# Masking, subtraction of row maxima and exponents in the last stage of a two-layer graph attention kernel: GpSimd's part is spread over TensorE and VectorE

## The edit

All 22 pieces get their mask from TensorE's seventh matmul, and GpSimd's additions of masks are gone. The subtractions for blocks 1, 3 and 5 move from GpSimd to VectorE. ScalarE takes block 1's two exponents before the last two evictions rather than after them, and VectorE's and TensorE's orders in the stage are rearranged to fit. GpSimd keeps one small selection on a column.

```diff
--- before.py
+++ after.py
@@ -230,7 +230,6 @@
 
         first_half, second_half = ([(h, t, min(t + n, T)) for t in range(0, T, n)] for h, n in enumerate(PER_BANK))
         SCORES = first_half[:-1] + second_half[:1] + first_half[-1:] + second_half[1:]
-        POOL_MASKED = range(0, len(SCORES) - 2, 2)
         FIRST_END = SCORES.index(first_half[-1])
         NORM_AT, TURN_AT = 7, 10
         assert TURN_AT < FIRST_END and FIRST_END % 2 == 1
@@ -347,31 +346,9 @@
                 load_adj(k)
                 if k % CPS == 3 and k >= 2 * CPS and UT * (k // CPS - 2) < OT:
                     keep_own(k // CPS - 2)
-            def less_biggest(e):
-
-                h, a, z = EXPS[e]
-                pool.wait_ge(bc_ok, h + 1)
-                for n, (h2, a2, z2) in enumerate(SCORES):
-
-                    if h2 == h and a2 < z and a < z2:
-                        pool.wait_ge(*((masked_ok, n // 2 + 1) if n in POOL_MASKED else (raw_ok, n + 1)))
-                nc.gpsimd.tensor_tensor(sc[h][:, a:z], sc[h][:, a:z], off[h].unsqueeze(1).broadcast_to([P, z - a, WIDTH[h]]), ALU.add).then_inc(odd_sub_ok, 1)
-
-
-            pool.wait_ge(mask1_ok, OWN_CHUNKS)
-            for n, (h, a, z) in enumerate(SCORES):
-                if n in POOL_MASKED:
-                    c = slice(*HALVES[h])
-                    pool.wait_ge(raw_ok, n + 1)
-                    nc.gpsimd.tensor_tensor(sc[h][:, a:z], sc[h][:, a:z], mask1[:, a:z, c], ALU.add).then_inc(masked_ok, 1)
-                if n == FIRST_END + 3:
-                    less_biggest(1)
-
             pool.wait_ge(raw_ok, len(SCORES))
             nc.gpsimd.affine_select(out=nodes_raw[:, T - 1:T], in_=nodes_raw[:, T - 1:T], compare_op=ALU.is_gt,
                                     fill=LOWEST, base=N - (T - 1) * P, pattern=[[0, 1]], channel_multiplier=-1).then_inc(z_masked, 1)
-            less_biggest(3)
-            less_biggest(5)
 
         @block.scalar
         def _(act):
@@ -524,7 +501,7 @@
             def exponent_high(e):
 
                 h, a, z = EXPS[e]
-                act.wait_ge((sub_ok, odd_sub_ok)[e % 2], e // 2 + 1)
+                act.wait_ge(sub_ok, e + 1)
                 nc.scalar.activation(p_hl[:, 0, a:z, HALVES[h][0]:HALVES[h][1]], sc[h][:, a:z], ACT.Exp, bias=lnp_hi, scale=l1scale).then_inc(p_hi, 1)
 
             def exponent(e):
@@ -561,11 +538,12 @@
                 if n == FIRST_END + 4:
                     exponent_high(0)
                     exponent(0)
-            exponent_high(1)
-            exponent(1)
+                if n == FIRST_END + 6:
+                    exponent_high(1)
+                    exponent(1)
             exponent_high(2)
+            exponent(2)
             maxima_in(1)
-            exponent(2)
             for e in range(3, 6):
                 exponent_high(e)
                 exponent(e)
@@ -953,7 +931,7 @@
             def biggest(n):
 
                 h, a, z = SCORES[n]
-                vec.wait_ge(*((masked_ok, n // 2 + 1) if n in POOL_MASKED else (raw_ok, n + 1)))
+                vec.wait_ge(raw_ok, n + 1)
                 top = runmax[h][:, 0:z - a]
                 if a == 0:
                     v.tensor_copy(top, sc[h][:, a:z]).then_inc(mx_ok, 1)
@@ -1002,13 +980,15 @@
             biggest(FIRST_END + 1)
             negate(0)
             biggest(FIRST_END + 2)
+            biggest(FIRST_END + 3)
             less_biggest(0)
-            biggest(FIRST_END + 3)
             biggest(FIRST_END + 4)
+            less_biggest(1)
+            biggest(FIRST_END + 5)
+            exp_low(0)
             less_biggest(2)
-            exp_low(0)
-            biggest(FIRST_END + 5)
             biggest(FIRST_END + 6)
+            exp_low(1)
             biggest(FIRST_END + 7)
             biggest(FIRST_END + 8)
             assert FIRST_END + 8 == len(SCORES) - 1
@@ -1017,13 +997,14 @@
             vec.wait_ge(z_masked, 1)
             step(v.tensor_reduce(zmax, nodes_raw, X, ALU.max))
             v.nop().then_inc(zmax_in, 1)
+            less_biggest(3)
             negate(1)
 
             vec.wait_ge(negm_ok, 2)
             free(v.tensor_scalar(keep[:, :], negm[:, :], 0.5 * MASKED, None, ALU.is_lt))
-            exp_low(1)
+            exp_low(2)
             less_biggest(4)
-            exp_low(2)
+            less_biggest(5)
             vec.wait_ge(z_mm, 1)
             step(v.tensor_reduce(zmax_all, tr[0][:, 2 * P:3 * P], X, ALU.max))
             v.tensor_scalar(zmax_all, zmax_all, -1.0, unsc[:, G_ND:G_ND + 1], ALU.mult, ALU.mult).then_inc(zneg_ok, 1)
@@ -1261,9 +1242,7 @@
                     psum = SC_BANKS[n % 4][:, (t - a) * w:(t - a + 1) * w]
                     hs, qs = turned(t), [[qt[:, q, k, first:first + w] for k in range(KC)] for q in range(2)]
                     nc.tensor.matmul(psum, hs[0][0], qs[0][0], start=True, stop=False)
-                    if n not in POOL_MASKED:
-
-                        nc.tensor.matmul(psum[:, 0:WIDTH[h]], ident_bf[:, :], mask1[:, t, first:end], start=False, stop=False)
+                    nc.tensor.matmul(psum[:, 0:WIDTH[h]], ident_bf[:, :], mask1[:, t, first:end], start=False, stop=False)
                     nc.tensor.matmul(psum, hs[0][0], qs[1][0], start=False, stop=False)
                     nc.tensor.matmul(psum, hs[1][0], qs[0][0], start=False, stop=False)
                     nc.tensor.matmul(psum, hs[0][1], qs[0][1], start=False, stop=False)
@@ -1346,12 +1325,12 @@
             both(0, 0)
             both(0, 1)
             both(1, 0)
+            both(1, 1)
             max_turn(1)
             max_spread(1)
             pe.wait_ge(zmax_in, 1)
             nc.tensor.transpose(tr[0][:, 2 * P:3 * P], zmax.broadcast_to([P, P]), ident[:, :]).then_inc(z_mm, 1)
             both(2, 0)
-            both(1, 1)
             both(3, 0)
             both(2, 1)
             for i in range(2):
```

## The computation

```python
def _L1_gnn_ref(x, adj, weight, bias, node_w, edge_w):
    NEG_BIG = -9000000000000000.0
    node_att = jax.nn.softmax(x @ node_w, axis=0)
    h = x @ edge_w
    e = h @ h.T
    e = jnp.where(adj > 0, e, NEG_BIG)
    edge_att = jax.nn.softmax(e, axis=1)
    combined_att = node_att * edge_att
    support = x @ weight
    output = adj * combined_att @ support
    return output + bias
h = jnp.maximum(_layernorm(x, axis=-1), 0.0)
x = x + _L0_gnn_ref(h, adj, adj, ...)
h = jnp.maximum(_layernorm(x, axis=-1), 0.0)
x = x + _L1_gnn_ref(h, adj, ...)
```

## Where the time went without the edit

| what | value |
|---|---|
| median time, 3 runs | 475.37 us |
| time of the profiled execution, and its span | 474.17 us, 472.4 us |
| busy over the span: PE, DVE, ACT, POOL | 93%, 92%, 73%, 17% |
| busy 425 to 430 us: PE, DVE, ACT, POOL | 4.09, 4.90, 4.59, 4.90 us |
| busy 430 to 435 us: PE, DVE, ACT, POOL | 0.00, 5.00, 3.60, 5.00 us |
| busy 435 to 440 us: PE, DVE, ACT, POOL | 3.27, 4.65, 0.00, 0.33 us |
| granted TensorE clock, 420 to 430, 430 to 435, 435 to 440, 440 us on | 1.00, 0.79, 0.53, 1.00 |
| one matmul with the mask, 161 columns wide at most, in the chain of waits (L1266) | 0.07 us |
| last eviction of scores (L558) starts | 428.03 us |
| ScalarE idle before it takes in the second half's maxima (L539, 441.76 us) | 7.92 us |

### Its profile

One profiled execution on the slowest core, in us unless ns is written; L12 is line 12 of the kernel. 1 busy time (PEld: TensorE's weight loads), 2 busy tenths in 40 slices (PEclk: granted clock), 3 DMA queues, 4 the chain that ended last, 5 costly groups with the idle time before them and its releaser, 6 DMA issues.

```text
span 472.4 us, 10599 instructions; the slowest of 8 cores (468.7 to 472.4 us)
## 1 busy us (share of the span) xinstructions
PE 439.4 (93%) x4059; PEld 366.4 (78%) x4059; DVE 436.2 (92%) x1098; ACT 345.2 (73%) x661; POOL 80.0 (17%) x118
## 2 busy tenths in 40 slices
PE   8797999978999999999999999999999999983797
PEld 8644666857888887888888888888888888983575
DVE  2889979998999999999999999999999987989984
ACT  1243669885998889798979797979797935646570
POOL 1135400101212110001110101010101001448200
PEclk9989999998999999999999999999999999998899
DMA  7927300543466563647474747464747015700001
GB/s 176 285 44 104 71 3 0 75 73 48 70 98 95 78 114 77 91 91 104 73 122 72 109 76 114 69 120 62 130 62 129 1 46 141 185 13 1 2 0 37
DMA packets 31443, 38.48 MB, mean 81 GB/s; under 512 B 1920, under 2 KB 22304, under 8 KB 31392
## 3 DMA queue, kind: packets, MB, share of 16 engines
q0 software_dynamic: 9360, 22.16, 32.6%
q1 hardware_dynamic: 21264, 14.69, 11.1%
q10 hardware_dynamic: 768, 0.95, 0.9%
HBM read 56.11 MB, written 3.83 MB: 127 GB/s over the span
## 4 chain that ended last, share of the span: by engine, by line
DVE 52%; ACT 25%; PE 12%; issue 7%; DMA 3%; POOL 0%; SPq 0%; ACTq 0%; DVEq 0%; POOLq 0%
DVE work L830 14%; DVE work L712 10%; ACT work L445 8%; ACT work L453 8%; PE acc L226 5%; PE acc L1317 4%; DMA work<-in_x 3%; DVE mix L869 2%; ACT hrow L391 2%; DVE work L962 2%; DVE work L984 2%; ACT ht L400 2%; DVE hparts L706 2%; DVE stats L893 2%; DVE mix L855 2%
## 5 line engine op out<-in xcount | busy, mean ns | idle before, releaser
L1191 PE MATMUL acc<-yv,work 128*128 128x258 f16 x1352 | 170.8, 273 | 6.2 <-DVE mix L869 6.2
L1203 PE MATMUL acc<-yv,work 128*128 128x257 f16 x1352 | 170.8, 274 | 1.5 <-DVE work L712 1.4
L830 DVE SCALAR_TENSOR_TENSOR work<-work,kgcol 128x256 f32<-128x256 f32 x338 | 155.3, 468 | 0.0
L1191 PEld LDWEIGHTS acc<-yv,work 128*128 128x128 f16 x1352 | 130.2, 97 | 26.8 <-DVE mix L869 8.3
L1203 PEld LDWEIGHTS acc<-yv,work 128*128 128x128 f16 x1352 | 131.6, 98 | 20.7 <-DVE work L712 2.3
L445 ACT ACTIVATE work<-work,bcol 128x256 f32<-128x256 f32 x338 | 141.8, 502 | 4.4 <-DVE work L712 4.0
L712 DVE TENSOR_TENSOR work<-work 128x1280 f16<-128x1280 f32 (+1 forms) x65 | 99.3, 1527 | 1.5 <-ACT work L453 1.5
L453 ACT ACTIVATE work<-work 128x1280 f16<-128x1280 f32 (+1 forms) x65 | 85.0, 1307 | 17.1 <-DVE work L830 17.1
L318 POOL DMA_DIRECT2D work<-in_strips x65 | 34.9, 537 | 267.6 <-PE acc L1203 144.1
L226 PE MATMUL acc<-whi,ht 128*128 128x512 f16 (+3 forms) x224 | 42.0, 278 | 5.9 <-DVE ht L700 3.0
L1317 PE MATMUL acc<-work 128*128 128x257 f16 (+1 forms) x208 | 26.6, 283 | 10.5 <-DVE work L984 9.3
(11 more groups left out here) (159 smaller groups left out, 534.9 us busy)
## 6 DMA issues: line engine op xcount, KB each, us to landing
work<-in_strips POOLq DMA_DIRECT2D x52, 320.0 KB, 5.4
work<-in_strips POOLq DMA_DIRECT2D x13, 384.0 KB, 4.5
xin<-in_x SPq DMA_DIRECT2D x13, 256.0 KB, 6.3
work<-h_rows SPq DMA_DIRECT2D x2, 1536.0 KB, 11.5
h_rows<-hparts SPq DMA_DIRECT2D x13, 128.0 KB, 1.8
work<-in_x SPq DMA_DIRECT2D x2, 768.0 KB, 15.3
work<-in_x SPq DMA_DIRECT2D x1, 1280.0 KB, 17.0
h_rows<-whi SPq DMA_DIRECT2D x7, 128.0 KB, 2.3
```

The costliest lines, as they stand in the source:

```text
L830: v.scalar_tensor_tensor(out=w, in0=w, scalar=kgcol[:, j:j + 1], in1=a_ring[:, k % AR, j - a, :], op0=ALU.min, op1=ALU.mult).then_inc(mask ...
L1191: nc.tensor.matmul(bank_a(i)[:, 0:D + 2], a_ring[:, k % AR, j - a, c], yv[:, j, (Y_HI, Y_LO)[q], :], start=(j == 0 and q == 0), stop=(j == ...
L1203: mm = nc.tensor.matmul(bank_w(i)[:, 0:D + 1], x_ring[:, k % XR, q, j - a, c], yv[:, j, (V_HI, V_CROSS)[q], 0:D + 1], start=(j == 0 and q ...
```

## Forecast, written ahead of the run

The prediction took VectorE to bound the last stage until block 3's low part, TensorE after it. From 475.4 us, 9.3 us less stretch against 4.8 us of subtractions won 4.5, masks cost 0.5: 471.4 us, 8 times in 10 within 469.0 to 474.2.

## On the chip

The kernel now needs 0.95% less time.

The changed kernel took 470.63 us (median of 4 runs, 470.27 to 471.95) against 475.47 us for the kernel before (4 runs). The ratio is 0.9905, with a 95% interval from 0.9883 to 0.9927: about 4.5 us, or 1%, faster. The profiled execution spans 468.9 us on its slowest core, which is core 6 as before (472.4 us).

What follows compares the result with a forecast made beforehand.

Steps and rivals of the forecast that it cites:

- VectorE bounds the stage up to the low part of block 3, TensorE behind it: Last stage: VectorE sets the pace until block 3's low part; then TensorE multiplies without a gap from 451.62 us.
- 9.3 us of stretched rows go: VectorE's rows beside GpSimd shorten: low part by 3.8 us, two running maxima by 3.4, subtraction of 1600 elements by 2.1.
- 4.8 us of subtractions are added: VectorE takes over subtractions of 1280, 1792 and 1120 elements before block 3's low part: 1.5, 2.0 and 1.3 us.
- Half a microsecond of the masks' 2.1 us stays: TensorE's 24 added mask tiles cost 2.1 us; VectorE's lag and TensorE's wait for the fold absorb all but 0.5 us.
- Block 1's exponents delay the last evictions, VectorE has work meanwhile, and ScalarE's idle 7.9 us shrink: Last stage: the evictions come later but VectorE has work ready; ScalarE's idle 7.9 us before the second maxima shrink.
- The way to be slower, 478 us: VectorE waits for later evictions and maxima, clock falls: some 4 us of win against 6.9 us added; slower: chance 0.08.

## Afterwards

### Why the prediction was right

The forecast was 471.4 us in a range from 469.0 to 474.2, and 470.63 us was measured. The main cause of the 4.8 us is that GpSimd no longer reads SBUF while VectorE runs instructions with two SBUF inputs. That took 9.4 us off VectorE's rows, for 4.8 us of work that it took over. Three additions put back on GpSimd beside the changed kernel, for which nothing waits, made it 6 to 7 us slower: a ratio of 1.0037 to the kernel before in place of 0.9905, and 77.9 us in place of 71.1 for the last stage, taken from VectorE's first memset in it to the end. Three fills of 2.23 us there, which only write, made it no slower (71.0 us). The masks bring a second, smaller cause: with them alone put back on GpSimd the stage is 2.1 us longer, and there VectorE waits for their result and none of its rows is stretched.

- *VectorE bounds the stage up to the low part of block 3, TensorE behind it.* Right in the main. On the slowest core TensorE's final stretch starts 50.2 us into the stage instead of 54.9 (448.15 instead of 451.62 us in the span) and begins with the same 68 products in 8.19 us. VectorE is not alone in setting the pace before it: in the changed kernel it stands 1.50 us for an eviction of scores that ScalarE takes only after two exponents of block 0 (1.46 and 1.45 us). And on core 3 TensorE had no gap from 437.44 us on, 118 products in 16.12 us at a granted clock of 0.50 from 435 to 440 us and 0.74 from 440 to 445; its stage was 0.8 us longer than the others'.
- *9.3 us of stretched rows go.* Right: two maxima went from 4.80 to 1.31 us, the first low part from 5.25 to 1.48, the subtraction of 1600 elements from 3.96 to about 1.8. That is 9.4 us. The stretch had been a wait for GpSimd's instruction inside VectorE's own row: the first low part ended at 436.68 us, 1.35 us after GpSimd's subtraction, about its normal time.
- *4.8 us of subtractions are added.* Right: 1.48, 2.02 and 1.3 us. The first of them took GpSimd 2.91 us before and costs VectorE 1.48. The net of 4.6 us fits what the stretch from the first half's maxima to block 3's low part lost, 4.8 us (30.2 to 25.4).
- *Half a microsecond of the masks' 2.1 us stays.* This term was mis-sized: 0.1 us is left up to the first half's maxima. They came in 24.6 us into the stage before and 24.7 us after, as TensorE had waited 1.6 us for VectorE's fold, and in the changed kernel has no such wait. With the masks alone moved to TensorE, the stage became 2.05 us shorter, not longer: a mask on GpSimd lies between the eviction and the maximum, and putting the masks back on GpSimd made VectorE wait 2.50 and 2.65 us in place of 1.52 and 1.50.
- *Block 1's exponents delay the last evictions, VectorE has work meanwhile, and ScalarE's idle 7.9 us shrink.* Right, and worth nothing by itself: the idle time shrank to 2.6 us, and with these two exponents put back behind the last evictions it was 2.6 us too and the stage took 71.0 us again.
- *What the sum did not have.* On five of the eight cores of the kernel before, the stage was 0.8 us longer than on the slowest core, from which the rows were read: on core 0, one of them, the granted clock was 0.50 (the level of 1.2 GHz) from 430 to 440 us, 20 products between the first low part and the second maxima took 4.48 in place of 3.83 us, and VectorE waited 1.47 in place of 0.60 us for the transposes. In the changed kernel VectorE has a subtraction to do at that point and does not wait. The stage became 5.1 us shorter in the mean and 4.7 us on the slowest core.
- *The way to be slower, 478 us.* The thing it named, maxima and evictions that come late while GpSimd's price stays, is real. The new orders with GpSimd's work left in place took 480.79 us (ratio 1.0104): VectorE waited 2.50 and 4.05 us for masks that came behind the later evictions, in place of 0.94. The change escaped it since GpSimd left together with the reordering.

The Trainium skill states the rule, in "SBUF — State Buffer", section "Who interferes with whom": a VectorE instruction with two SBUF inputs contends with a GpSimd instruction that reads SBUF, and not with one that only writes it, and whoever comes second is fully blocked. The traces here agree in each part: 2.62 us for a 0.66 us maximum beside a reading addition, 0.66 us beside a fill, and an addition of 1120 elements on GpSimd at 3.77 us when it came second, where one of 1280 that came first took 2.45.

What is not separated: the subtractions and the orders were only moved together (3.0 us of the 5.1). The order alone, on the old division of work, is a loss of 4.2 us of stage; what the subtractions would gain in the old order was not run.

### What to carry to other kernels

Work given to GpSimd beside a VectorE that is busy with two-input instructions is not parallel work: an addition of 1280 or 1792 elements takes GpSimd 2.45 or 3.36 us undisturbed, during which such an instruction of VectorE stands, where VectorE does the same work itself in 1.48 or 2.02. Before taking a long VectorE row for its cost, compare its duration with another row of the same shape, and its end with the end of GpSimd's instruction. Fills can stay on GpSimd, as three of 2.23 us cost nothing here; and an idle stretch of the engine that waits for VectorE is only worth filling if VectorE gets shorter by it.

### What the runs showed of the hardware that had not been expected

Which instruction has to wait is a matter of the moment. With the masks alone moved to TensorE, the wait for GpSimd's subtraction of 1792 elements went from the low part (5.25 to 1.49 us) to the four maxima behind it (2.77 to 6.57 us): the two together took 8.0 us before and 8.1 after.

A wait of TensorE can be followed by slow products. With the three idle additions on GpSimd six of eight cores lost 1.5 to 1.8 us more than the other two. On core 3, one of the six, the 68 products with which TensorE's final stretch begins took 9.85 us after 2.28 us of waiting for VectorE's low part, at a granted clock of 0.66 in their first 5 us (between the levels of 1.2 and 2.4 GHz: part of the time at each). On core 2 they took 8.19 us after 1.09 us of waiting, at 1.00. Over the stage the six had waited 6.6 to 6.8 us for the low parts, the two 5.5. No run varied this wait alone, so that it brought the lower clock is not shown; core 2 had a stretch of 5 us at 0.50 as well, but earlier, from 441 to 446 us, ahead of that wait.

In several kernels the stage length repeats to some 0.1 us over the cores (73.1 to 73.2 with the masks back on GpSimd, 74.1 on all eight with the masks alone moved), while its start lay anywhere from 393.2 to 399.0 us. So a change in the last stage is measured more sharply by the stage than by the whole time.
